# A layer stack with linear attention: the first batch's work follows its own chunks, gates by tanh, and two DRAM fills are issued elsewhere

### What is the reference?

```python
x = x + 0.5 * _L0_ffn_ref(_layernorm(x), ...)     # router, 8 experts of 256 slots
x = x + _L0_attn_ref(_layernorm(x), ...)          # linear attention, below
x = x + 0.5 * _L0_ffn_ref(_layernorm(x), ...)

q = elu((x @ Wq.T) * SCALE) + 1                   # 16 heads of 8
k = elu(x @ Wk.T) + 1
v = x @ Wv.T
gate = sigmoid(x @ Wg.T + bg)                     # one per head and token
def step(S, inp):                                 # scan over the 1024 tokens
    q_t, k_t, v_t, g_t = inp
    S = g_t[:, :, None, None] * S + k_t[..., :, None] * v_t[..., None, :]
    return (S, einsum('bhi,bhij->bhj', q_t, S))
y = ys @ Wo.T
```

### What does the change do?

Linear attention no longer runs the common turning stage. For each of chunks 0 and 1 TensorE turns the chunk, makes its feature products and its gate product; then come the first two value products, and only then the turns and gates of chunks 2 and 3 and their features. VectorE writes the normalised chunks 0 and 1, takes the variances of chunk 2, maps the first batch's features, and then writes chunks 2 and 3 before its loop; the second batch's maps follow in steps 3 to 6 of the loop where they were in steps 0 to 3. ScalarE makes a gate in two passes, tanh of half the input and then half of it plus one half, where it was one sigmoid. In the capacity expert layer the later chunks are turned at steps 7, 8, 10 and 12 of the expert loop, where it was 4, 6, 8 and 10. The two fills are issued once all tokens of the first expert layer are added: one ahead of the expert weights, one behind them.

```diff
@@ -52,6 +52,7 @@
 NS = len(STEPS)
 Z0 = 3
 HALVES = ((0, T // 2), (T // 2, T))
+NEXT_CHUNK = {0: 2, 2: 3, 7: 4, 8: 5, 10: 6, 12: 7}
 PARTS = (HALVES, HALVES, HALVES, ((0, T),))
 ZSTEPS = [GR // 2 * NS + Z0 + n for n in range(16)] + [3 * GR // 4 * NS + Z0 + n for n in range(9)]
 ROOTS = {4: (0, 8, 2), 13: (0, 8, 4), 18: (8, 12, 5), 23: (8, 12, 6)}
@@ -179,6 +180,8 @@
         MV = sb("MV", [P, T, 2])
         RSTD = sb("RSTD", [P, T])
         EPS1 = sb("EPS1", [P, 1])
+        HALF = sb("HALF", [P, 1])
+        BGH = sb("BGH", [P, 1])
         FILL = sb("FILL", [P, P + 1])
         MT = sb("MT", [P, 4, P], BF16)
         B2 = sb("B2", [P, E * P])
@@ -324,6 +327,8 @@
         consts_made = sem("consts_made")
         fill_made = sem("fill_made")
         eps_made = sem("eps_made")
+        half_made = sem("half_made")
+        gate_half = sem("gate_half")
         ids_made = sem("ids_made")
         slots_filled = [sem(f"slots_filled{k}") for k in range(4)]
         scattered0 = [sem(f"scattered0{p}") for p in range(2)]
@@ -502,15 +507,20 @@
                 sp.dma_start(sx0_rows[p], FILL[:, 0:P].unsqueeze(1).to_broadcast([P, T, P])).then_inc(slots_filled[p], 16)
 
             sp.dma_start(C[:, EARLY:FFN0], params[:, EARLY:FFN0]).then_inc(ffn0_loaded, 16)
-            for k in (2, 3):
+            sp.dma_start(C[:, FFN0:NCOL], params[:, FFN0:NCOL]).then_inc(rest_loaded, 16)
+
+            def fill_slots(k):
+
                 sp.dma_start(sx_rows[k], FILL[:, :].unsqueeze(1).to_broadcast([P, NT, P + 1])).then_inc(slots_filled[k], 16)
-            sp.dma_start(C[:, FFN0:NCOL], params[:, FFN0:NCOL]).then_inc(rest_loaded, 16)
+
             def load_experts():
 
                 sp.wait_ge(x_updated, T)
+                fill_slots(2)
                 for e in range(E):
                     sp.dma_start(WT[:, e * WB:(e + 1) * WB], f1_pack[e]).then_inc(w_loaded, 16)
                 sp.dma_start(B2[:, :], f1_b2[:, :]).then_inc(w_loaded, 16)
+                fill_slots(3)
 
             def moe(kind, k):
 
@@ -631,12 +641,6 @@
                         i = nc.tensor.matmul(PS[:, 2, t * E:(t + 1) * E], XNT[:, t * P:(t + 1) * P], wr,
                                              start=True, stop=True)
                     return i
-
-                def gates(c):
-                    pe.wait_ge(rest_loaded, 16)
-                    pe.wait_ge(xt_copied, 4 * ln + c + 1)
-                    nc.tensor.matmul(PS[:, 4 + c, :], col("a0_wg"), XNT[:, c * 512:(c + 1) * 512],
-                                     start=True, stop=True).then_inc(g_done, 1)
 
                 def turn(c):
 
@@ -679,10 +683,6 @@
                 else:
                     for c in range(T // 4):
                         turn(c)
-                        if kind == "lin" and c >= 1:
-                            gates(c - 1)
-                    if kind == "lin":
-                        gates(T // 4 - 1)
 
             def counts(k, p):
 
@@ -736,13 +736,10 @@
                     turn(0)
                     turn(1)
                     for n in range(2 * E):
-                        if n % 2 == 0 and n // 2 + 2 < len(chunks):
-                            if n // 2 + 2 == 4:
-
-                                down(n - 1)
-                            turn(n // 2 + 2)
+                        if n in NEXT_CHUNK:
+                            turn(NEXT_CHUNK[n])
                         up(n)
-                        if n >= 1 and n != 4:
+                        if n >= 1:
                             down(n - 1)
                     down(2 * E - 1)
                     return
@@ -786,8 +783,23 @@
                 down1(NT - 1)
 
             def linear(ln):
-                pe.wait_ge(xt_copied, 4 * ln + 4)
                 pe.wait_ge(rest_loaded, 16)
+
+                def turn(c):
+
+                    pe.wait_ge(xn_ready, T * ln + 4 * c + 4)
+                    if c < 2:
+                        pe.wait_ge(xt_copied, 4 * ln + c - 1)
+                    bank = (0, 1, 6, 7)[c]
+                    for t in range(4 * c, 4 * c + 4):
+                        i = nc.tensor.transpose(PS[:, bank, (t % 4) * P:(t % 4 + 1) * P], XN[:, t, 0:P], ident)
+                    i.then_inc(xt_turned, 1)
+                    pe.wait_ge(xt_copied, 4 * ln + c + 1)
+
+                def gates(c):
+
+                    nc.tensor.matmul(PS[:, 4 + c, :], col("a0_wg"), XNT[:, c * 512:(c + 1) * 512],
+                                     start=True, stop=True).then_inc(g_done, 1)
 
                 def features(n):
 
@@ -852,10 +864,21 @@
                                                  Y[:, b, t * P:(t + 1) * P], col("a0_wo"), start=True, stop=True)
                         i.then_inc(lin_done, 1)
 
-                for n in range(8):
+                for c in range(2):
+                    turn(c)
+                    features(2 * c)
+                    features(2 * c + 1)
+                    gates(c)
+                values(0)
+                values(1)
+                for c in range(2, 4):
+                    turn(c)
+                    gates(c)
+                for n in range(4, 8):
                     features(n)
                 for n in range(B * DH):
-                    values(n)
+                    if n >= 2:
+                        values(n)
 
                     if n >= SL and (n - SL) % 4 == 0:
                         sums((n - SL) // 4)
@@ -987,7 +1010,8 @@
             pe.wait_ge(early_loaded, 16)
             pe.wait_ge(consts_made, 3)
             for kind, ln, k in STAGES:
-                norm_turned(ln, kind, k)
+                if kind != "lin":
+                    norm_turned(ln, kind, k)
                 if kind in ("ffn0", "ffn1"):
                     moe(kind, ln, k)
                 elif kind == "lin":
@@ -1058,8 +1082,8 @@
                 base = before(k, 2 * E, NT)
                 if kind == "ffn0":
                     for n in range(2 * E):
-                        if n % 2 == 0 and n // 2 + 2 < len(chunks):
-                            copy_turned(n // 2 + 2)
+                        if n in NEXT_CHUNK:
+                            copy_turned(NEXT_CHUNK[n])
                         act.wait_ge(hid_done, base + n + 1)
                         if n >= 2:
                             act.wait_ge(eo_done, base + n - 1)
@@ -1087,12 +1111,25 @@
                         act.wait_ge(eo_done, base + i - 1)
                     nc.scalar.activation(HG[:, i % 2, :], HB[:, i % 2, :], ACT.Gelu).then_inc(hid_active, 1)
 
-            def linear():
-                for c in range(4):
+            def linear(ln):
+                def turned(c):
+
+                    bank = (0, 1, 6, 7)[c]
+                    act.wait_ge(xt_turned, 4 * ln + c + 1)
+                    nc.scalar.copy(XNT[:, c * 512:(c + 1) * 512], PS[:, bank, :]).then_inc(xt_copied, 1)
+
+                def gate(c):
+
+
+                    four = GT[:, c * 512:(c + 1) * 512]
                     act.wait_ge(g_done, c + 1)
-                    nc.scalar.activation(GT[:, c * 512:(c + 1) * 512], PS[:, 4 + c, :], ACT.Sigmoid,
-                                         bias=col("a0_bg")).then_inc(g_ready, 1)
-                for n in range(8):
+                    nc.scalar.activation(four, PS[:, 4 + c, :], ACT.Tanh, bias=BGH[:, :], scale=0.5
+                                         ).then_inc(gate_half, 1)
+                    act.wait_ge(gate_half, c + 1)
+                    nc.scalar.activation(four, four, ACT.Identity, bias=HALF[:, :], scale=0.5).then_inc(g_ready, 1)
+
+                def feature(n):
+
                     w = n % 2
                     scale = (1.0, QSCALE)[w]
                     act.wait_ge(qk_done, n + 1)
@@ -1104,6 +1141,22 @@
                     if n >= 4:
                         act.wait_ge(relu_done, n + 1)
                     nc.scalar.activation(power, PS[:, bank, :], ACT.Exp, scale=scale).then_inc(exq_done, 1)
+
+                act.wait_ge(half_made, 2)
+                for c in range(2):
+                    std(c)
+                    turned(c)
+                for n in range(4):
+                    feature(n)
+                gate(0)
+                gate(1)
+                std(2)
+                std(3)
+                for c in range(2, 4):
+                    turned(c)
+                    gate(c)
+                for n in range(4, 8):
+                    feature(n)
                 copy_y(0)
 
             def soft():
@@ -1157,11 +1210,12 @@
                 nc.scalar.activation(TABLE[:, :], EPS1[:, :], ACT.Sqrt)
 
             for kind, ln, k in STAGES:
+                if kind == "lin":
+                    linear(ln)
+                    continue
                 norm_turned(ln, ln == 5)
                 if kind in ("ffn0", "ffn1"):
                     moe(kind, k)
-                elif kind == "lin":
-                    linear()
                 else:
                     soft()
 
@@ -1234,6 +1288,8 @@
```

(24 more changed lines are left out.)

### What did one profiled run look like?

The page is one execution under the profiler, slowest core; times in us unless marked ns, Lnnn a source line. Parts: engine busy times, 40 slices in busy tenths (PEclk is TensorE's granted clock), DMA queues, the critical chain, the costliest instruction groups (busy, mean ns, idle before and its releaser), DMA issues.

```text
span 907.5 us, 14256 instructions
## 1 busy us (share of the span) xinstructions
PE 674.5 (74%) x4580; PEld 347.8 (38%) x4580; DVE 575.6 (63%) x1110; ACT 446.9 (49%) x853; POOL 330.8 (36%) x767
## 2 busy tenths in 40 slices
PE   4082777627327947499999999999999999930993
PEld 4071322516217944113333434343333423330893
DVE  5426599843732447597788787879987895060343
ACT  2051601204105635027777677867767678910661
POOL 0615166163552421622332324143432444206242
PEclk9997989759558986559999999999999999965897
DMA  8963400025213011650020202020020000001203
GB/s 252 198 168 82 194 0 1 0 71 157 39 41 80 29 56 58 177 112 1 2 53 2 54 2 55 1 55 1 14 42 1 2 2 1 2 0 55 76 28 99
DMA packets 56857, 51.31 MB, mean 57 GB/s; under 512 B 6080, under 2 KB 46732, under 8 KB 56528
## 3 DMA queue, kind: packets, MB, share of 16 engines
q1 hardware_dynamic: 52096, 42.19, 18.4%
q0 software_dynamic: 4544, 7.60, 3.3%
q10 hardware_dynamic: 144, 0.61, 0.2%
HBM read 30.04 MB, written 21.80 MB: 57 GB/s over the span
## 4 chain that ended last, share of the span: by engine, by line
PE 52%; DVE 21%; issue 8%; DMA 7%; POOL 5%; ACT 5%; SPq 0%; POOLq 0%; ACTq 0%; DVEq 0%
PE PS L982 13%; PE PS L924 11%; PE PS L949 11%; DVE ARENA L1599 5%; PE PS L762 5%; PE PS L773 5%; DVE XN L1209 2%; POOL ARENA L1652 2%; POOL slots_x L1661 2%; DVE ARENA L1558 2%; DVE PS L1549 2%; DMA ARENA<-slots_x 2%; DVE STATS L1182 1%; ACT ARENA L1148 1%; PE PS L709 1%
## 5 line engine op out<-in xcount | busy, mean ns | idle before, releaser
L1599 DVE TENSOR_REDUCE ARENA<-PS 128x1 f32<-128x1024 f32 x256 | 300.9, 1219 | 65.6 <-PE PS L924 64.9
L1148 ACT ACTIVATE ARENA<-PS 128x512 f32<-128x512 f32 x512 | 272.8, 610 | 73.0 <-PE PS L949 67.8
L924 PE MATMUL PS<-ARENA 72*128 72x512 bf16 x512 | 164.6, 405 | 17.7 <-DMA ARENA<-k_parts 11.4
L949 PE MATMUL PS<-ARENA 75*128 75x512 bf16 x512 | 162.4, 384 | 0.0
L982 PE MATMUL PS<-ARENA 128*8 128x128 f32 (+8 forms) x1920 | 151.3, 430 | 1.0 <-POOL ARENA L1751 0.6
L1751 POOL TENSOR_SCALAR_AFFINE_SELECT ARENA<-ARENA 128x128 f32<-128x128 f32 x256 | 74.3, 295 | 144.0 <-ACT ARENA L1148 143.7
L1516 DVE TENSOR_TENSOR ARENA<-PS,ARENA 128x512 f32<-128x512 f32 x46 | 31.8, 692 | 82.7 <-PE PS L762 82.7
L949 PEld LDWEIGHTS PS<-ARENA 75*128 75x128 bf16 x512 | 47.5, 97 | 91.4 <-ACT ARENA L1148 41.1
L924 PEld LDWEIGHTS PS<-ARENA 72*128 72x128 bf16 x512 | 42.6, 99 | 102.4 <-DVE ARENA L1599 38.9
L709 PE MATMUL PS<-C,ARENA 128*128 128x128 f32 x110 | 22.0, 344 | 80.3 <-DMA ARENA<-slots_x 80.3
L647 PE MATMUL PS<-C,XN 128*128 128x128 f32 x96 | 23.4, 395 | 70.4 <-DVE XN L1209 69.1
(11 more groups left out here) (166 smaller groups left out, 853.1 us busy)
## 6 DMA issues: line engine op xcount, KB each, us to landing
ARENA<-q_parts SPq DMA_DIRECT2D x24, 192.0 KB
ARENA<-k_parts SPq DMA_DIRECT2D x24, 192.0 KB
ARENA<-pack_dram SPq DMA_DIRECT2D x8, 514.0 KB, 6.8
ARENA<-slots_x SPq DMA_DIRECT2D x16, 256.0 KB, 3.9
slots_y<-ARENA SPq DMA_DIRECT2D x32, 128.0 KB, 2.4
slots_x<-FILL SPq DMA_DIRECT2D x2, 1483.5 KB, 23.5
ARENA<-slots_x SPq DMA_DIRECT2D x10, 258.0 KB, 4.1
k_parts<-ARENA SPq DMA_DIRECT2D x10, 256.0 KB, 3.4
```

The costliest lines, as they stand in the source:

```text
L924: ins = nc.tensor.matmul(PS[:, slot + c, :], Q3[0:KQ, G % Q3R, g, i * P:(i + 1) * P], K3[0:KQ, G % Q3R, g, c * 512:(c + 1) * 512], start=T ...
L949: nc.tensor.matmul(PS[:, bank, 0:w], K3[0:MR + 3, G % Q3R, i, j * P:(j + 1) * P], Q3[0:MR + 3, G % Q3R, i, half * 512:half * 512 + w], sta ...
L1148: nc.scalar.activation(PT[:, n % NPT, 0:w], PS[:, bank_of[x], 0:w], ACT.Exp).then_inc(b_exp, 1)
L1599: nc.vector.tensor_reduce(NM[:, k % 4, i:i + 1], PS[:, slot:slot + 2, :].rearrange("p b n -> p (b n)"), AX.X, ALU.max, negate=True).then_i ...
```

### How long did it take before?

| | |
|---|---|
| median of 3 runs | 909.74 us (909.63 to 914.75) |
| profiled execution | 909.32 us, span 907.5 us |
| busy, share of the span | PE 74%, DVE 63%, ACT 49%, PE weight loads 38%, POOL 36% |
| chain that ended last | PE 52%, DVE 21%, issue 8%, DMA 7%, POOL 5%, ACT 5% |
| fills of the later slots | 2 DMAs of 1483.5 KB, median 23.5 us to landing |

### What did the forecast say?

The prediction took the chain of waits in three stretches of the first 260 us as the bound: first expert layer 8.4, linear attention 5 and second expert layer 1.8 us sum to 15.2 us, giving 894.5 us, range 889 to 901.

### What happened to the run time?

New time over old: 0.9868, so faster.

The changed kernel takes 899.49 us, median of four runs (898.11 to 900.29); the kernel before took 910.50 us in four runs (909.63 to 914.75). The ratio is 0.9868, 95% interval 0.9834 to 0.9903: 1.3% faster, about 11 us.

The account below looks back on a forecast made before the run.

Parts of the forecast that it names:

- start the first layer at 39.6 us: First expert layer: without the fills the last parameters are in by about 32 us, so TensorE starts at 39.6, not 47.43.
- 8.4 us expected at the first gather: First expert layer: earlier TensorE start plus one turn of 0.6 us moved behind the first half, about 8.4 us gained.
- priced the moved fills at nothing: Moved fills run beside linear attention, where only expert weights load, and are wanted much later: no cost.
- the scan loop starts about 5 us nearer to the first gather: Linear attention: the scan loop's first product starts near 98.8 us instead of 103.70, about 5 us gained.
- had ScalarE start the features 16.9 us behind the first gather: Linear attention: ScalarE starts the first batch's features at 81.8 us and ends them near 88.
- counted the loop as unchanged: Linear attention's scan loop: the feature maps between scans only move by three steps; no loss was priced.
- charged the second pass and the table loads against the overlap: Linear attention: extra table loads and the second pass per gate eat the rest of the overlap, leaving about 5 us.
- 1.8 us from the later turns: Second expert layer: up and down products fill TensorE's 1.16 us wait and a turn moves back, about 1.8 us gained.
- a lower granted clock in the softmax attention: Softmax attention: matmuls busy about 478 us, 4% more is 19 us, giving about 914 us; slower was given 0.03.

### Why was the prediction right, and where its sum was off?

**The main cause.** The forecast was 894.5 us, 15.2 us less. The kernel became about 11 us faster, 910.50 to 899.49 us, by three parts: the two zero fills, and the last parameters queued behind them, no longer run beside the scatters of the first expert layer, which land in 2.2 us instead of 9.6 (3.0 us of the time when the fills alone were moved); the later turns stand behind the first half's expert steps, which brings the first gather nearer in both expert layers with capacity (5.3 us alone, of which its trace shows 3.8 us); and the scan loop of linear attention starts after two chunks' features instead of four (5.6 us alone, of which its trace shows 3.0 us at the last product). The three alone sum to 13.9 us, more than the whole, but within what the intervals allow. One trace of the kernel before and one of the changed kernel put the whole together: 7.6 us at the first gather, 1.3 us more at the end of linear attention, 0.8 us less by the first turn of the second expert layer, and 1.0 us more from there to its first gather. That is 9.1 us, and 10.2 us in the span. The forecast's sum of 15.2 us was too large by 4 us, by these traces mostly in linear attention, and the time stayed within the range of 889 to 901 us by 1.5 us.

**The fills: the mechanism and the start were right.** The prediction had TensorE start the first layer at 39.6 us instead of 47.43; it started at 39.61, and in the three other kernels with the fills moved at 39.80 to 40.18. The size of the gain is less sure than that: with the fills at the start three other kernels began at 45.44 to 46.80 us, so 47.43 is the latest of four. Of 8.4 us expected at the first gather 7.57 came; TensorE then set the pace, as forecast, busy 17.60 of 17.69 us from its first turn to that gather. The Trainium skill, in "DMA: Bandwidth & Descriptors" under "Queues, rings and completion order", says that each DMA engine takes turns between the queues that have work for it, packet by packet; the landing time of 9.6 us beside the fills and 2.2 us without them fits a share of that kind, but no run here shows the order of the packets. In the time the move is worth less than at the gather, 3.0 us alone and 3.4 us by the medians when it is taken out of the changed kernel, where the intervals overlap.

The prediction priced the moved fills at nothing. Beside the loop that holds: it took 58.1 us with the fills next to it and 58.1 us with them put back to the start. But the traces return part of the lead later, in the second expert layer, where no fill runs. From TensorE's first turn there to the first gather it took 17.1 us in two kernels with the fills at the start and 18.3 to 18.7 us in three with them moved; in the old order of turns, 19.3 and 19.4 us with the fills at the start and 21.2 us with them moved. So by these eight traces, one of each kernel, between 1.2 and 1.9 us of the lead went there. Why was not found; the granted clock alone does not explain it (17.06 us and 18.37 us, both at 0.88).

**Linear attention: the term that was mis-sized.** The prediction said that the scan loop starts about 5 us nearer to the first gather and that this lasts. In the trace of the changed kernel the loop started 3.7 us nearer, and by its last product 1.3 us were left; with linear attention changed alone it was 4.5 and 3.0 us. Two steps were off.

- It had ScalarE start the features 16.9 us behind the first gather, right after the second chunk's turn, and the first product 17.0 us later. The features started 20.2 us behind the gather, and from there the first product took 14.9 us, so the excess was 1.2 us. The delay lies ahead of that turn. A table load that had stood ahead of ScalarE's wait now stood behind it and put 1.3 us on the way to the first chunk's root. And the first chunk's features and gate now stand ahead of the second chunk's turn in TensorE's program and held it from 70.65 to 75.93 us, 3.2 us past the writing of the chunk's XN. They ran at a granted clock of 0.50 and took 5.28 us, where the second chunk's took 2.84 us at 1.00: by these rows the lower clock is 2.4 us of the delay, and clock and table load together would explain all of it (an estimate; no run changed either).
- It counted the loop as unchanged. The third value product stands behind the turns, gates and features of the second batch, and VectorE stood 1.73 us for it; the loop took 58.1 us instead of 55.7. With that one product moved ahead of the four features the wait was gone, the loop took 55.7 us, and its last product came 4.7 us nearer to the first gather than in the kernel before, close to the 5 us forecast. The kernel then took 897.48 us, 2.0 us less by the medians, which is not clear of noise.

**The gates by tanh: no gain that can be measured.** The prediction charged the second pass and the table loads against the overlap, and gave tanh no price of its own. With the sigmoid back in the new order the time was 897.87 us, no difference that can be measured: for each batch tanh saves a table load of 1.28 us and pays it with a pass of 0.72 us for each of the batch's two gates. The Trainium skill, in "ScalarE: Activation LUTs" under "What ACT_TABLE_LOAD costs", gives 1283 ns for a load and 1380 ns more for a drain; this trace shows the 1.28 us, and the next pass 0.02 us behind the load, with no drain of that size.

**The second expert layer.** The prediction expected 1.8 us from the later turns, which fill TensorE's wait of 1.16 us for the second half's rows. From first turn to first gather 1.03 us came in the changed kernel, and 2.3 us with the turns changed alone and the fills left early. Of the wait of 1.16 us, 0.62 us is left in the changed kernel.

**What did not happen.** The prediction named a lower granted clock in the softmax attention as what could make the kernel slower. It did not come: the clock was 0.89 in both traces, and the same stretch took 524.2 us before and 523.1 us after.

### What carries over to other kernels?

When work is moved forward on one engine, list what its queue then holds ahead of the next thing that another engine waits for: here a 2 us product behind 3.6 us of features made the scan engine wait 1.73 us, about half of what the new order had won. Bulk transfers that nobody needs yet belong behind the small ones on the path: here a scatter landed in 9.6 us beside them and in 2.2 us without them. A lead won early should be read at each later event of the trace, because stretches of the same program can return part of it, as the second expert layer did here.

### What did the runs show of the hardware?

A stretch that no part of the change touches took longer when TensorE's granted clock was lower: from the last product to the first scatter of the second expert layer 26.63 us at 0.74 before and 27.35 us at 0.62 after (means that mix its two levels, 1.2 and 2.4 GHz), with the four transposes of the first chunk at 1.06 us instead of 0.61. TensorE's wait ahead of the last projection was 3.34 us in both, so that wait does not explain it. The same six matmuls of linear attention took 5.28 us at 0.50 and 2.84 us at 1.00.

A table load does not always start as soon as ScalarE is idle. The load for the first root of linear attention ran ahead of the wait for the variances in the three kernels with the common turning stage (68.39 us, 3.36 us ahead of the root, in the kernel before), and 0.07 us behind the variances in the changed one and behind the same wait in the four others with its order.

Issuing the two fills held SyncE's queue for 10.44 us together behind other transfers at the start, and for 0.36 and 0.43 us around the expert weights, whose eight issues took 8.11 us there instead of 3.89.
